# Four normalising passes of an attention unit on GpSimd instead of a split with VectorE

## The edit

GpSimd runs all four normalising passes of each unit (three before, and two in the last pair's code). VectorE runs none (one before, and two in the last pair's code), nor the wait on its own reciprocal ahead of them. TensorE's transposes wait for one semaphore in place of two.

```diff
-        POOLS_SHARE = {False: 3, True: 2}
...
                         wait_at(pe, s["norm_ok"], i, UB, u + 1)
-                        wait_at(pe, s["norm2_ok"], i, UB, u + 1)
                         wait_at(pe, s["ptl_ok"], i, UB, u)
...
                         wait_at(pool, s["recip_ok"], i, UB, u + 1)
                         carry(pool, g.pool_passed)
-                        for a in range(POOLS_SHARE[last]):
+                        for a in range(2 * IT):
                             ins = pool.tensor_scalar(prob[u % 2][:, a, :], prob[u % 2][:, a, :],
                                                      recip[:, u % 2, a:a + 1], 1.0, ALU.mult, ALU.mult)
                         ins.then_inc(s["norm_ok"], 1)
...
                         dve.reciprocal(recip[:, u % 2, :], sums[:, u % 2, :]).then_inc(s["recip_ok"], 1)
-                        wait_at(dve, s["recip_ok"], i, UB, u + 1)
-                        carry(dve, g.dve_passed)
-                        for a in range(POOLS_SHARE[last], 2 * IT):
-                            ins = dve.tensor_scalar(prob[u % 2][:, a, :], prob[u % 2][:, a, :],
-                                                    recip[:, u % 2, a:a + 1], 1.0, ALU.mult, ALU.mult)
-                        ins.then_inc(s["norm2_ok"], 1)
```

More of the change, by code:

```diff
@@ L909, in stage_heads @@
         names = ("projected", "qkh_ok", "qkl_ok", "vh_ok", "vl_ok", "scored", "biased", "exp_ok",
-                 "recip_ok", "norm_ok", "norm2_ok", "turned", "pth_ok", "ptl_ok", "multiplied", "oh_ok", "ol_ok")
+                 "recip_ok", "norm_ok", "turned", "pth_ok", "ptl_ok", "multiplied", "oh_ok", "ol_ok")
         s = {n: m.sem(n) for n in names}
```

## What the kernel has to compute

```python
dots = jnp.einsum('bhid,bhjd->bhij', q, k) * scale
dots = dots + _rel_bias(rel_emb, n)[None]
attn = jax.nn.softmax(dots, axis=-1)
out = jnp.einsum('bhij,bhjd->bhid', attn, v)
```

## Baseline

| | |
|---|---|
| time, median of 3 runs | 688.14 us (687.85 to 690.76) |
| profiled execution, its time | 687.77 us |
| profiled execution, its span | 686.1 us |
| heads stage, 312 to 466 us: TensorE busy | 140.9 of 154 us |
| VectorE busy | 137.2 us |
| ScalarE busy | 137.0 us |
| GpSimd busy | 70.5 us |
| granted TensorE clock in that stretch | 0.99 |

### Its profile

The page is one execution under the profiler, slowest core; times in us unless marked ns, Lnnn a source line. Parts: engine busy times, 40 slices in busy tenths (PEclk is TensorE's granted clock), DMA queues, the critical chain, the costliest instruction groups (busy, mean ns, idle before and its releaser), DMA issues. The chain is left out here.

```text
span 686.1 us, 12022 instructions
## 1 busy us (share of the span) xinstructions
PE 604.0 (88%) x4122; PEld 532.6 (78%) x4122; DVE 408.5 (60%) x1054; ACT 396.4 (58%) x788; POOL 358.4 (52%) x305
## 2 busy tenths in 40 slices
PE   7999649999999999988999999866975997999950
PEld 6889538998999999866888888766943887999950
DVE  4555225564556357337999999984685987234433
ACT  5776144766577464228999999974143324466610
POOL 5978245886696564104545454330752854066545
PEclk9999959999999999999999999999998998999985
DMA  8959993345333400011001112013450026057445
GB/s 269 396 168 102 104 330 124 123 154 169 132 129 124 154 1 16 16 61 40 14 29 38 38 38 84 0 62 115 173 184 1 24 77 202 21 162 231 141 113 146
DMA packets 38158, 77.33 MB, mean 113 GB/s; under 512 B 4352, under 2 KB 16192, under 8 KB 37600
## 3 DMA queue, kind: packets, MB, share of 16 engines
q1 hardware_dynamic: 36576, 72.53, 34.9%
q0 software_dynamic: 1536, 4.20, 2.3%
HBM read 60.79 MB, written 15.93 MB: 112 GB/s over the span
## 5 line engine op out<-in xcount | busy, mean ns | idle before, releaser
L620 POOL TENSOR_TENSOR front_cTl<-front_rawT,front_cTh 128x1024 fp32r<-128x1024 f32 x31 | 73.7, 2384 | 49.0 <-ACT front_cTh L464 49.0
L628 POOL TENSOR_TENSOR front_cNl<-front_rawN,front_cNh 128x1024 fp32r<-128x1024 f32 x32 | 76.5, 2392 | 32.1 <-ACT front_cNh L473 32.1
L1088 POOL TENSOR_SCALAR all_lent<-all_lent,heads_recip 128x256 f32<-128x256 f32 x90 | 45.6, 520 | 80.9 <-DVE heads_recip L1127 80.9
L79 PE MATMUL front_pO<-front_cNh,front_pth 128*128 128x256 f32 x256 | 78.1, 305 | 0.0
L489 ACT ACTIVATE front_pth<-front_ring 128x512 fp32r<-128x512 f32 x64 | 38.1, 595 | 62.1 <-PE front_ring L281 61.8
L81 PE MATMUL front_pO<-front_cNh,front_ptl 128*128 128x256 f32 x256 | 72.8, 284 | 0.0
L80 PE MATMUL front_pO<-front_cNl,front_pth 128*128 128x256 f32 x256 | 72.7, 284 | 0.0
L725 DVE TENSOR_TENSOR front_ptl<-front_ring,front_pth 128x512 fp32r<-128x512 f32 x64 | 43.9, 686 | 37.9 <-ACT front_pth L489 37.8
L1041 ACT ACTIVATE all_lent<-all_lent,heads_negmax 128x256 f32<-128x256 f32 x128 | 63.2, 498 | 0.1
L281 PE MATMUL front_ring<-all_ident,front_prob 128*128 128x128 f32 x256 | 39.3, 276 | 17.0 <-DVE front_eh L790 16.4
L79 PE MATMUL front_pS<-front_cTh,front_qh 128*128 128x512 f32 x126 | 50.4, 400 | 0.4 <-DVE front_cTl L825 0.4
(11 more groups left out here) (281 smaller groups left out, 1930.8 us busy)
## 6 DMA issues: line engine op xcount, KB each, us to landing
front_rawT<-ctxT SPq DMA_DIRECT2D x32, 512.0 KB, 5.4
front_rawN<-ctxN SPq DMA_DIRECT2D x32, 512.0 KB, 4.0
bias_table<-front_table SPq DMA_DIRECT2D x1, 4096.0 KB, 43.1
all_room<-fc SPq DMA_DIRECT2D x8, 512.0 KB, 3.7
all_small<-fc SPq DMA_DIRECT2D x8, 512.0 KB, 4.9
heads_bias<-bias_table SPq DMA_DIRECT2D x8, 384.0 KB, 3.3
places<-out_zeros SPq DMA_DIRECT2D x8, 320.0 KB, 8.2
all_x<-Wqk SPq DMA_DIRECT2D x8, 256.0 KB, 3.1
```

What stands on the lines that cost most here:

```text
L79: pe.matmul(out, lhs[0], rhs[0], start=start, stop=False)
L620: pool.tensor_tensor(lo, rawT[:, h % RING, :, :], hi.bitcast(F32), ALU.subtract).then_inc(s["cTl_ok"] if st else first_l[half], 1)
L628: pool.tensor_tensor(lo, rawN[:, h % RING, :, :], hi.bitcast(F32), ALU.subtract).then_inc(s["cNl_ok"], 1)
L1088: ins = pool.tensor_scalar(prob[u % 2][:, a, :], prob[u % 2][:, a, :], recip[:, u % 2, a:a + 1], 1.0, ALU.mult, ALU.mult)
```

## Timing with the edit

The edit cost 0.61% of the run time.

| | before | after |
|---|---|---|
| time, median (lowest to highest) | 688.14 us (687.62 to 690.76, 5 runs) | 693.27 us (690.95 to 693.43, 5 runs) |
| ratio after to before | | 1.0061 (95% interval 1.0036 to 1.0086) |
| span of the profiled execution | 686.1 us | 691.1 us |
| first to last reciprocal of the heads stage | 148.73 us | 152.68 us |
| first 24 units, mean of one | 4.825 us | 5.00 us |

The change made the kernel slower by 0.6%, 4 to 5 us. The stage times are read off the start of each unit's reciprocal on VectorE, one per unit: 311.83 to 460.56 us before, 313.77 to 466.45 after. The heads stage took 3.95 us more, all of it in the first 24 units (24 times 0.175 is 4.2).

What follows compares the result with a forecast made beforehand. The heads stage was taken as bound by the loop transposes, bias, reciprocal, GpSimd's passes: 5.03 us a unit against 4.75, 24 times 0.27 giving 6.5, less ScalarE-held units about plus 6; forecast 694.0 us, range 688.5 to 698.5.

Steps and rivals of the forecast that it cites:

- GpSimd has about 0.3 us to spare and the fourth pass costs more: Heads stage, one unit read: GpSimd ends some 0.3 us before it would hold the transposes; a fourth pass costs median 477 ns.
- The loop after the change takes 5.03 us: Transposes to bias 1.24 us, to reciprocal 1.38, reciprocal 0.17, to GpSimd 0.21, four passes 1.91, hand-over about 0.12.
- The first 24 units take 4.75 us before: Heads stage before the change: 4.75 us a unit in the first 24, against 5.03 after; growth 0.27 each, 6.5 us together.
- In some units ScalarE holds anyway: First 24 units: ScalarE sets the time in some, so the 6.5 us growth becomes about plus 6.
- In the last pair little changes: Last pair: a unit takes 4.99 us through VectorE's two passes and subtraction; GpSimd's four replace that at about 5.03.
- VectorE's freed time cannot shorten the loop: Heads stage: about 0.5 us a unit leaves VectorE but not the loop, since the bias still waits for the transposes.
- The total: Whole kernel: 694.0 us, range 688.5 to 698.5; chances 0.08 faster, 0.20 within 0.5%, 0.72 slower.
- The strongest way to the other side: VectorE's fullness delays the bias; freeing it brings reciprocals up to 0.5 us forward, gains 0.15 a unit: 683.5 us; faster 0.08.

## Review

### Why the prediction was right, and which step was off

The main cause: the fourth pass lengthened a loop that runs from a unit's transposes through the bias of the next unit but one, the reciprocal behind it on VectorE and all GpSimd passes to the next transposes. With four passes that loop takes 4.94 us, longer than the 4.70 us of TensorE's own work for a unit, so it became what sets the unit. A kernel with the same four passes, but with the first head's transposes waiting for two of them only, took 685.5 us against 693.3: the loop was shorter by half of the transposes, the work the same, and TensorE went through a unit in 4.70 us with no idle time. With a fifth pass on GpSimd the place decided: ahead of the four, inside the loop, a unit took 0.54 us more (711.0 us in a single run), and behind the signal to the transposes the kernel took 692.9 us, as with four.

- *GpSimd has about 0.3 us to spare and the fourth pass costs more.* Right for the unit that was read, not for the stage. In the first 24 units before, the transposes began 0.06 to 0.53 us behind GpSimd's end, in ten of them 0.14 us or less, where 0.05 is enough after the change; so many units had 0.1 us or less to spare. The fourth pass lengthened GpSimd's run from 1.49 to 1.55 us in most units to 1.85. The transposes' wait, ended by VectorE's subtraction in the unit that was read, is ended by GpSimd after the change, and most units went from 4.70 to 4.94 us or from 4.79 and 4.88 to 4.94 and 5.11.
- *The loop after the change takes 5.03 us.* It took 4.95 in the unit read from the trace. The passes took 1.85 us together, not 1.91: the median of 477 ns is the length of one record, and four in a row overlap, 0.46 us from one to the next. The hand-over to the transposes was 0.05 us, not 0.12. Of the first 24 units 15 took 4.93 to 4.95 us. Six, one for each new pair of heads, where VectorE's code has one more wait before the bias, had 1.44 or 1.45 us from the transposes to the bias in place of 1.27 and took 5.11 to 5.22; these and three of 5.01 or 5.02 brought the mean to 5.00.
- *The first 24 units take 4.75 us before.* This is the step that failed: they took 4.825, by the starts of their reciprocals. The forecast does not say how it got the 4.75, but one way fits: its mean of 4.8 us over all units includes a last interval of only 3.0 us, with the pipeline running empty; with the last seven intervals all taken at 4.99, its 149.3 us leave 4.77 for each of the first 24. The growth, 5.03 less 4.75 by the forecast's own terms, is 0.28 us a unit, which it wrote as 0.27. Measured it is 5.00 less 4.825, 0.175, and the stage grew by 3.95 us where about 6 was forecast.
- *In some units ScalarE holds anyway.* Three of the first 24 units did not grow: 5.23, 5.21 and 5.17 us before, 5.16, 5.22 and 5.17 after. In both kernels their transposes began 0.14 or 0.15 us behind VectorE's subtraction, which had waited for ScalarE's copy of the transposed tile, and that for TensorE's product with v. That ScalarE itself is the limit there is not shown.
- *In the last pair little changes.* Right: 32.68 us against 32.93 for the last seven intervals. Two passes leave VectorE's way to the subtraction and two enter GpSimd's.
- *VectorE's freed time cannot shorten the loop.* Right. From 345 to 455 us of the stage VectorE was busy for 101.4 us before and 90.7 after, and its bias waited 9.4 us for the transposes after, 0.2 before. By itself the relief was worth next to nothing before the loop grew: with VectorE's passes left out and GpSimd's kept as before, the first 24 units took 4.81 us each instead of 4.825. In the last pair, where VectorE's two passes did stand in the chain, the same removal gave 2.6 us.
- *The total.* 694.0 us was forecast and 693.27 measured, closer than the steps, and that is partly luck: the median moved by 5.1 us, of which the stage explains 3.95. In the two profiled executions the first reciprocal came 1.94 us later after the change, although nothing ahead of it was changed; in four other kernels with an identical front part it came at 312.2 to 313.3 us, and the span outside the stage ranged from 536.3 to 539.8 us over six kernels. So the 1 us or so that the stage does not explain lies within the scatter of the rest.

The strongest way to the other side was that VectorE's fullness, and not its wait for the transposes, held the bias and so the reciprocals, and that freeing it would gain 0.15 us a unit. Half of it was so: before, VectorE was full, and from 345 to 455 us its bias waited only 0.2 us in all. But in 18 of the first 24 units the bias already started 1.24 to 1.28 us behind the start of the transposes, and after the change, with VectorE idle ahead of it in most of them, 1.26 to 1.28 in the same 18: there was nothing to bring forward. Nor does the 0.15 come out of the forecast's terms: the 0.5 us taken off VectorE less a pass of 0.477 leaves 0.02.

### What to carry to other kernels

A nearly full engine is not yet the one that sets the time: before taking work off it, add up the loop through all engines, from one wait round to the same wait of the next unit, and compare it with the work of the fullest engine for that unit; here VectorE was busy 92% of the time from 345 to 455 us, and its relief alone was worth 0.4 us in the first 24 units. Work that has to move into such a loop can be paid for by splitting the signal behind it: letting the transposes of the first head start after two of the four passes took the stage from 152.7 to 146.6 us with no work removed, and below the 148.7 of the kernel before. The Trainium skill, Perfetto Trace Analysis, section Optimizing Scalar/DVE Operations, says that offloading some work from a saturated VectorE to GpSimd "may make sense", and adds that between these two it might not help, as they share an SBUF read port. In this case it did not help, but for another reason: the pass was handed to the engine whose passes stood in the loop.

### What the runs showed of the hardware

A pass on GpSimd was slowed by a pass on VectorE beside it, but little. In the last pair's code two GpSimd passes took 1.07 to 1.12 us while VectorE ran two of its own (0.78 to 0.84 us), and 0.93 us in the kernel without VectorE's passes. In the first 24 units three GpSimd passes took 1.49 to 1.55 us in most units beside one of VectorE's, and 1.38 or 1.39 without it. The longest single GpSimd pass was 644 ns before and 490 ns after. So moving a pass from VectorE to GpSimd cost GpSimd's chain 0.30 to 0.36 us (1.85 less 1.55 or 1.49), not a whole pass of 0.46.

The Trainium skill, SBUF — State Buffer, section Who interferes with whom, says that VectorE in a 2-port mode, which its `tensor_scalar` can enter, and GpSimd exclude each other for a whole instruction, the later one blocked in full. The direction agrees with the trace; the size does not look like it, 0.14 to 0.19 us for two passes side by side with 0.78 us and more of VectorE's. Whether VectorE's pass was in such a mode, no run here shows.
